# Where the projected token tiles wait for their stores: two homes, or three for the first twelve own tiles

## What was changed

The upper third of `s_slab` (columns 8192 to 12287) becomes a home with number 4: 2048 columns for keys and values, 1024 for queries and 1024 for the gate. Own tiles 0 to 11 go round the homes 0, 1 and 4; own tiles 12 to 15 go on with 0 and 1. Home 4 has a semaphore of its own. The wait ahead of the first eviction now asks whether the home was used before, instead of whether the tile's number is at least 4. As two of the early weight blocks land in that part of `s_slab`, GpSimd waits ahead of them for the stores of own tile 11. The layout of memory is otherwise the same.

```diff
--- before.py
+++ after.py
@@ -156,8 +156,10 @@
     xn3 = s_xn[:, :].rearrange("p (c t) -> p c t", c=8)
     s_qs = [s_qs2[:, i * D:(i + 1) * D] for i in range(2)]
     s_gs = [s_gs2[:, i * D:(i + 1) * D] for i in range(2)]
-    kvt = [s_kv[0], s_kv[1], s_qs2, s_gs2]
+    kvt = [s_kv[0], s_kv[1], s_qs2, s_gs2, s_slab[:, 8192:10240]]
+    s_qs3, s_gs3 = s_slab[:, 10240:11264], s_slab[:, 11264:12288]
     kv4 = [x[:, :].rearrange("p (g w e) -> p g w e", g=4, w=2) for x in kvt]
+    qs_of, gs_of = {0: s_qs[0], 1: s_qs[1], 4: s_qs3}, {0: s_gs[0], 1: s_gs[1], 4: s_gs3}
     st0.close()
 
 
@@ -307,7 +309,7 @@
     q_bg, q_bsp = sem("q_bg"), sem("q_bsp")
     q_scat, q_gtab, q_grep = sem("q_scat"), sem("q_gtab"), sem("q_grep")
     q_xn = sem("q_xn")
-    q_st = [sem(f"q_st{i}") for i in range(4)]
+    q_st = [sem(f"q_st{i}") for i in range(5)]
     q_x0 = [sem(f"q_x0{i}") for i in range(3)]
     q_one = sem("q_one")
     q_b = [sem(f"q_b{i}") for i in range(9)]
@@ -381,9 +383,11 @@
 
     tiles = [(b, tt) for b in range(NB) for tt in range(4)]
     N_HALO = 4 * HB
-    home = [k & 3 if k < N_HALO else k & 1 for k in range(len(tiles))]
+    N_TRIO = 12
+    home = [k & 3 for k in range(N_HALO)]
+    home += [(0, 1, 4)[n % 3] if n < N_TRIO else n & 1 for n in range(len(tiles) - N_HALO)]
     st_at = []
-    count = [0] * 4
+    count = [0] * 5
     for k in range(len(tiles)):
         count[home[k]] += 16 if k < N_HALO else 48
         st_at.append((q_st[home[k]], count[home[k]]))
@@ -1557,7 +1561,7 @@
             k = 4 * b + tt
             i = home[k]
             gi = group(b, tt, m)
-            if m == 0 and k >= 4:
+            if m == 0 and i in home[:k]:
                 a.wait_ge(*st_at[max(j for j in range(k) if home[j] == i)])
             if m == 4 and k in (N_HALO, N_HALO + 1):
                 a.wait_ge(*st_at[N_HALO - 2])
@@ -1567,7 +1571,7 @@
                 a.activation(kv4[i][:, 2 * half:2 * half + 2, w, :],
                              p_gm[gi & 3][:, :].rearrange("p (g e) -> p g e", g=2), AF.Copy).then_inc(a_ev, 1)
             else:
-                a.activation(s_qs[i][:, half * 512:(half + 1) * 512], p_gm[gi & 3][:, :],
+                a.activation(qs_of[i][:, half * 512:(half + 1) * 512], p_gm[gi & 3][:, :],
                              AF.Copy, scale=0.125).then_inc(a_ev, 1)
 
         def evacuate(b, tt):
@@ -1580,7 +1584,7 @@
                 n0 = ga_before(b, tt)
                 for half in range(2):
                     a.wait_ge(v_ga, n0 + half + 1)
-                    a.activation(s_gs[home[k]][:, half * 512:(half + 1) * 512], s_gt[half][:, :],
+                    a.activation(gs_of[home[k]][:, half * 512:(half + 1) * 512], s_gt[half][:, :],
                                  AF.Sigmoid).then_inc(a_sig, 1)
 
         square(0, 0, 4)
@@ -1862,6 +1866,8 @@
                     convert_w3(n_early - 24)
                 n_early += 1
             if late:
+                if k - (4 * NB - 6) >= 4:
+                    g.wait_ge(*st_at[N_HALO + N_TRIO - 1])
                 up(0, k - (4 * NB - 6))
         n_w3c, n_wo = n_early - 24, 0
         for r in range(2):
@@ -1944,9 +1950,9 @@
             s.wait_ge(a_ev, ev_through(b, tt))
             s.dma_start(d_kv.ap()[r:r + 128, :], kvt[i][:, :]).then_inc(q_st[i], 16)
             if own(b):
-                s.dma_start(d_q.ap()[r - HALO:r - HALO + 128, :], s_qs[i]).then_inc(q_st[i], 16)
+                s.dma_start(d_q.ap()[r - HALO:r - HALO + 128, :], qs_of[i]).then_inc(q_st[i], 16)
                 s.wait_ge(a_sig, ga_before(b, tt) + 2)
-                s.dma_start(d_g.ap()[r - HALO:r - HALO + 128, :], s_gs[i]).then_inc(q_st[i], 16)
+                s.dma_start(d_g.ap()[r - HALO:r - HALO + 128, :], gs_of[i]).then_inc(q_st[i], 16)
 
         def load_half(r):
             n = 0
```

## The program it belongs to

```python
xn = _rmsnorm(x, norm1_scale)
qkv = xn @ w_qkv
q, k, v = jnp.split(qkv, 3, axis=-1)
...
scores = scores + pos_bias.T[None, :, None, :]
...
out = jnp.einsum('bhno,bhnod->bhnd', alpha, Vg)
...
gate = jax.nn.sigmoid(xn @ w_gate + b_gate)
x = x + out * gate @ w_out
```

## Baseline

| | before |
|---|---|
| median of the runs | 3210.7 us (3207.97 to 3216.42) |
| profiled execution, slowest core (core 3) | 3216.8 us span, granted clock 0.991 |
| fastest core's span | 3193.2 us |
| TensorE (PE) busy | 3121.2 us, 97% |
| VectorE (DVE) busy | 2051.6 us, 64% |
| ScalarE (ACT) busy | 1025.6 us, 32% |
| share of the chain that ended last | PE 80%, DVE 7%, DMA 6%, issue 4%, ACT 2% |

### One profiled run, no edit

How to read it: one execution, slowest core, us unless ns; L and a number is a source line. 1 busy time by engine, 2 the same in 40 slices (tenths; PEclk the granted TensorE clock), 3 DMA queues, 4 the chain that set the end, 5 groups by cost and what they waited for, 6 DMA issues and landing times.

```text
span 3216.8 us, 47148 instructions; the slowest of 8 cores (3193.2 to 3216.8 us)
## 1 busy us (share of the span) xinstructions
PE 3121.2 (97%) x15800; PEld 1434.2 (45%) x15800; DVE 2051.6 (64%) x2674; ACT 1025.6 (32%) x1855; POOL 225.2 (7%) x429
## 2 busy tenths in 40 slices
PE   7999899999999999999999999999999999999999
PEld 2444344444444444444444444444444444444444
DVE  5532188877774577778887777547777212477773
ACT  4543244323331233334433333213333101144420
POOL 0000000010000011000000100000000000000000
PEclk9999999999999999999999999999999999999999
DMA  8679766688878478887657787657776796568354
GB/s 265 178 160 167 156 134 120 123 151 157 161 143 239 112 151 158 148 164 147 119 124 137 162 164 162 143 198 148 146 145 130 274 298 195 143 166 180 85 138 142
DMA packets 253001, 517.13 MB, mean 161 GB/s; under 512 B 37968, under 2 KB 156128, under 8 KB 243808
## 3 DMA queue, kind: packets, MB, share of 16 engines
q0 software_dynamic: 61200, 235.43, 41.8%
q1 hardware_dynamic: 188912, 268.21, 28.9%
q10 hardware_dynamic: 2656, 10.49, 1.1%
HBM read 606.03 MB, written 121.40 MB: 226 GB/s over the span
## 4 chain that ended last, share of the span: by engine, by line
PE 80%; DVE 7%; DMA 6%; issue 4%; ACT 2%; SPq 1%; DVEq 0%; ACTq 0%; POOLq 0%
PE p_f L754 41%; PE p_f L730 9%; PE p_gm L622 8%; PE p_f L964 6%; PE p_f L849 3%; PE p_sr L849 2%; PE p_o L849 2%; DMA s_slab<-h_in 2%; PE p_o L808 2%; PE p_f L908 1%; DMA d_g<-s_gs 1%; PE p_o L908 1%; PE p_sr L908 1%; DMA s_R<-d_hid 1%; ACT s_P L1611 1%
## 5 line engine op out<-in xcount | busy, mean ns | idle before, releaser
L754 PE MATMUL p_f<-s_F,s_slab 128*128 128x512 bf16 x4784 | 1062.0, 380 | 5.6 <-DVE s_slab L1233 3.4
L754 PEld LDWEIGHTS p_f<-s_F,s_slab 128*128 128x128 bf16 x4784 | 461.2, 98 | 547.6 <-issue 12.0
L754 PE MATMUL p_f<-s_F,s_blk 128*128 128x512 bf16 x2384 | 540.2, 384 | 7.3 <-DVE s_blk L1233 3.7
L754 PEld LDWEIGHTS p_f<-s_F,s_blk 128*128 128x128 bf16 x2384 | 230.9, 99 | 283.9 <-issue 22.3
L622 PE MATMUL p_gm<-s_wm,s_xa 128*128 128x512 bf16 x1408 | 313.4, 384 | 24.2 <-ACT s_kv L1567 13.6
L964 PE MATMUL p_f<-s_R,s_slab 128*128 128x512 bf16 x1024 | 224.6, 381 | 3.2 <-DMA s_R<-d_hid 3.2
L730 PE MATMUL p_f<-s_blk,s_slab 128*128 128x512 bf16 x944 | 221.5, 379 | 5.9 <-ACT s_tm L1656 4.6
L622 PEld LDWEIGHTS p_gm<-s_wm,s_xa 128*128 128x128 bf16 x1408 | 138.4, 99 | 198.2 <-issue 37.9
L1667 ACT ACTIVATE s_stA<-s_tm,s_cst 128x512 bf16<-128x512 f32 x188 | 134.2, 719 | 258.6 <-DVE s_tm L1285 169.3
L1132 DVE TENSOR_REDUCE s_acc<-s_prod 128x256 f32<-128x1792 f32 x64 | 207.2, 3237 | 0.0
L1266 DVE TENSOR_TENSOR s_tm<-p_f,s_tm 128x512 f32<-128x512 f32 x64 | 44.2, 690 | 193.0 <-PE p_f L754 193.0
(11 more groups left out here) (225 smaller groups left out, 3659.8 us busy)
## 6 DMA issues: line engine op xcount, KB each, us to landing
s_slab<-h_in POOLq DMA_DIRECT2D x156, 512.0 KB, 7.5
s_ksp<-d_kv SPq DMA_DIRECT2D x192, 256.0 KB, 6.2
s_blk<-h_in POOLq DMA_DIRECT2D x76, 512.0 KB, 7.6
s_slab<-w_in POOLq DMA_DIRECT2D x54, 512.0 KB, 6.1
s_F<-d_frm SPq DMA_DIRECT2D x10, 1920.0 KB, 18.4
d_hid<-s_stA SPq DMA_DIRECT2D x32, 512.0 KB, 3.6
s_slab<-d_w POOLq DMA_DIRECT2D x16, 1024.0 KB, 10.3
d_frm<-s_stA SPq DMA_DIRECT2D x30, 384.0 KB, 4.7
```

What stands on the lines that cost most here:

```text
L754: mm = t.matmul(bank, wt[:, j * 128:(j + 1) * 128], s_F[i // 16][form][:, j * 512:(j + 1) * 512], start=(start and j == 0), stop=(j == 15) ...
```

## Measured

New time over old: 1.0044, so close to no change.

Over 20 runs of each kernel the ratio of after to before is 1.0044, with a 95% interval of 1.0027 to 1.0061. The medians are 3213.8 us before and 3222.6 us after. (Some runs of each kernel were disturbed, with a lower clock on one die; they are left out of every number here, but for two pairs on the undisturbed die of one such trace, said where they stand.) The forecast was 3205.5 us. It had been worked out from 3210.7 us, the median of three of these runs of the kernel before.

A forecast was written before the change was run, and what follows sets the result against it. TensorE was taken to bound the projections and later stages; 7.4 us gained at the first stop less 2.4 us given back at the second made 5.0 us off 3210.7. The forecast was 3205.5 us, between 3196 and 3212.

The forecast's parts named there:

- TensorE is the limit and stops twice, at own tiles 8 and 14: Projections: TensorE runs almost without a gap but stops for late stores of tiles 6 and 12, costing 7.4 and 10.1 us.
- the first stop goes with a third home: Own tile 8 would wait for tile 5, stored long before, instead of tile 6, so its 7.4 us stop goes.
- these 7.4 us come off the time: Own tile 8: 35 matmuls of 95 lost, 7.4 us with the low clock behind it, counted as gain.
- only 2.4 us are given back at the second stop, at tile 14: Own tile 14 waiting for tile 12: the stop grows, returning 2.4 us of the gain, an estimate between none and all.
- The way named as strongest for a slower time: Earlier conversions and stores crowd DMA queues, tile 12's store lands later, the second stop grows 14 us: 3217 us.
- The sum itself: Whole kernel: 7.4 - 2.4 = 5.0 us off 3210.7, with 3205.5 us predicted.
- the later stages, bound by TensorE, shift as a whole: Stages after the projections are bound by TensorE and shift as a whole; no separate size given.

The follow-up runs named there:

- five traced kernels: Kernels before, after and with the tile 8 wait put back, plus the before and after kernels ended behind the projections; all keep the half load ahead of tile 12.
- the wait put back: Changed kernel where own tile 8 again waits for tile 6's stores, here ended behind the projections: first core 419.7 us, second 428.9 us; whole 1.0005 of before.
- the two kernels ended behind the projections: Kernels before and after, each without feed-forward part and attention, with 256 matmuls behind the last own tile: 431.6 us before, 434.3 us after on the slowest core.
- four traces: Whole kernels before (3213.8 us), after (3222.6 us), changed with the half load behind tile 13's stores (3207.5 us), changed with the tile 8 wait put back (3226.4 us).

## Afterwards

### Why the prediction was wrong

**The main cause.** With two homes one core of a neighbouring pair (cores 0 and 1, 2 and 3, and so on) paused longer at own tile 8 than the other, and three of four pairs then ran 7.2 to 18.4 us apart. The third home took that pause away, and near 280 us all four pairs were within 1.9 us. Both cores then reached the heavy traffic of tiles 10 to 13 together: on core 0 the gate stores of tiles 10 and 11 took 26 to 29 us to land instead of 11 to 13, and the half load (the first 2 MB of the normalized input, four transfers) took SyncE 17.5 us to issue instead of 3.8. The stores of tile 12 wait behind it in SyncE's order, and tile 14 waits for them. The same holds over five traced kernels: tile 11's gate took 12.7 us in the median where the two cores were 7 us or more apart, and 27.1 us where they were at most 2.0 us apart; in two pairs with three homes, held 8.7 and 11.4 us apart by the wait put back, it took 10.8 to 14.6 us. In the two kernels ended behind the projections the earlier core of a pair ended at 417.5 us before and 427.8 us after. With the wait at tile 8 alone put back, all else of the change kept, it ended at 419.7 us, and the whole kernel was back at 1.0005 (0.9975 to 1.0035) of the kernel before. So the loss comes in the main from that wait's removal and not from the home in the slab. It is not whole: in the one traced execution of that whole kernel the stop at tile 14 was 8.8 us in the mean of eight cores, against 3.7 before and 11.8 after the change. That it works by way of the neighbour is read from the traces; no run changed one core of a pair alone, and which part the two cores share isn't shown. With the 2 MB half load moved behind the stores of tile 13 instead, the whole kernel took 3207.5 us, 15 us less than the changed one, and 0.9981 (0.9964 to 0.9998) of the kernel before beside it.

**That TensorE is the limit and stops twice, at own tiles 8 and 14,** was right for the core that was read, and so was the source of both stops, gate stores that land late.

**That the first stop goes with a third home** was right. On the slowest profiled core TensorE does 94 matmuls from 240 to 260 us where there were 60.

**That these 7.4 us come off the time** is the first step that failed. The stop was read on the slowest core of the profile, where it was one wait of 5.3 us with a lower clock behind it. But core 0 had no such stop and core 4 neither. A lag between the cores of a pair forms in the feed-forward part in any case: near 2985 us it was 11.0 to 20.2 us in all sixteen pairs of four traces, from 0.3 to 18.3 us where that part began. So taking away a stop that mostly one core of a pair had gave nothing that can be seen: in the kernels ended behind the projections the later core even ended 2.7 us later (hardly clear of noise), and the earlier one 10.3 us later.

**That only 2.4 us are given back at the second stop, at tile 14,** is the second and larger failure. On the slowest profiled core the stop at tile 14 grew from 8.3 to 12.4 us (core 3 before, core 7 after), on core 0 from 7.4 to 14.2, on core 1 from 2.4 to 13.0. In the mean of eight cores it grew from 3.7 to 11.8 us. That is more than the third home took away, 4.6 us at tile 8 and another 2.5 us at tile 12, a stop on three cores that the prediction, reading one core, didn't have. All stops of the projections together rose from 10.8 to 11.8 us. The feed-forward part still began 1.1 us earlier in the mean of this one execution (368.6 and 367.5 us); over the runs the eight cores' mean end rose by 9.4 us, between runs made on different occasions. On two chips the kernel before differed by 3 us in that mean, so the size is less sure than the sign.

**The way named as strongest for a slower time,** crowded DMA queues, a later store of tile 12 and a second stop 14 us longer, had the mechanism in the main. Tile 12's gate landed 7.3 us later on core 0, as it left SyncE 13.2 us later and then needed 19.8 us instead of 25.6; the neighbour's part was not in it, and 14 us were too many. A slower time had been given a chance of 7%, which was much too low. The profile before already hinted at it: the DMA share stood at 1.05 and 1.08 in the stretches from 220 to 260 us, so a buffer could bring the demand forward but hardly the landings.

**The sum itself:** its two terms give 3205.7 us and not 3205.5, which changes nothing.

**That the later stages, bound by TensorE, shift as a whole** holds for the pair, not for each core. The mean ends in the runs rose by 9.3 us on the first core of a pair to end and 9.5 us on the second, close to the 10.3 us of the first core's projections, while the second core's projections rose by 2.7. Why the lag forms is open. It isn't shown either that the first core's end is the one that counts: for four kernels, ended behind the projections and whole, the distance from the projections' end to the last end spreads over 5.8 us for the first core and over 6.9 us for the second. Nor was it tried whether the half load moved in the kernel with two homes gains the same.

### What to carry to other kernels

Before a buffer is added to take a stop away, see whether the DMA engines are busy all through that stretch: if they are, as here, the buffer can move the queue to the next transfer that matters, and the order in which one engine issues its transfers is the thing to change, here a 2 MB load ahead of a 256 KB store that an engine waits for. Read a stop on all cores, above all on a core and its neighbour: a stop that only one of the two has may be part of a lag that comes back anyway, and may be what keeps their heaviest traffic apart. And where the slowest core changes from run to run by 20 us, compare the means of earlier and later cores over many runs, not one profile.

### What the runs showed of the hardware

Issuing a transfer can itself take long. The first three of the half load's four transfers took SyncE 2.05 us to issue on core 0 before and 9.46 us after, and it issues nothing else meanwhile. The DMA's busy share doesn't tell the two apart: from 280 to 305 us it is 1.06 before and 1.05 after on this core, while the rate is 217 and 175 GB/s and tile 11's gate takes 10.9 and 25.9 us to land. The rate is no sure sign either: in the other three pairs its sum hardly changed or rose, though five of their six cores lost 11.6 to 15.5 us at tile 14.

Pairs of neighbouring cores settle at a distance. Fifteen of sixteen pairs in four traces lay 10.7 to 15.5 us apart near 1367 us, though they had begun the feed-forward part 0.3 to 18.3 us apart; the sixteenth, at 5.1 us there, was 19.7 us apart near 2985 us. In the runs the two cores of a pair ended 16.1 us apart before the change and 16.3 us after (means), and never less than 9.4 us.

A stop costs clock as well. On core 7 the granted clock is 0.81 on average from 320 to 340 us and 0.85 from 340 to 360, around the stop of 12.4 us, a mix of the levels 2.4 and 1.2 GHz, where the undisturbed stretches show 1.00.
